# Second expert matrices fetched per slot instead of once

**Profile.** One profiled execution on the slowest core, in us unless ns is written; L12 is line 12 of the kernel. 1 busy time (PEld: TensorE's weight loads), 2 busy tenths in 40 slices (PEclk: granted clock), 3 DMA queues, 4 the chain that ended last, 5 costly groups with the idle time before them and its releaser, 6 DMA issues. The chain is left out here.

```text
span 1308.6 us, 26932 instructions
## 1 busy us (share of the span) xinstructions
PE 1154.8 (88%) x9544; PEld 583.9 (45%) x9544; DVE 964.0 (74%) x1588; ACT 886.7 (68%) x1773; POOL 543.6 (42%) x887
## 2 busy tenths in 40 slices
PE   7969588899999999999999999996991499999995
PEld 4535222332333333333333332321870399999994
DVE  5645698898899999999989999930692266666663
ACT  4655146688788888888888888885660366666662
POOL 3000034455555746656666410200384134444443
PEclk9989588899899999999999999998995699999998
DMA  9996601151141241342421400001994212212210
GB/s 315 308 238 185 139 5 37 38 103 58 55 93 53 70 91 38 86 80 70 87 75 38 75 6 6 10 10 38 279 331 175 65 57 65 72 57 65 64 50 1
DMA packets 97763, 120.54 MB, mean 92 GB/s; under 512 B 30869, under 2 KB 81305, under 8 KB 96414
## 3 DMA queue, kind: packets, MB, share of 16 engines
q1 hardware_dynamic: 91682, 106.20, 30.4%
q0 software_dynamic: 5952, 12.62, 2.9%
HBM read 84.19 MB, written 37.99 MB: 93 GB/s over the span
## 5 line engine op out<-in xcount | busy, mean ns | idle before, releaser
L1154 DVE TENSOR_REDUCE part<-ps_s 128x2 f32<-128x1024 f32 (+2 forms) x576 | 636.5, 1158 | 62.6 <-PE ps_s L1019 41.8
L1116 ACT ACTIVATE pr<-ps_w 128x512 f32<-128x512 f32 (+2 forms) x1152 | 579.0, 578 | 136.6 <-PE ps_w L1044 129.7
L1044 PE MATMUL ps_w<-qh,kh 53*128 53x512 f16 (+3 forms) x1280 | 333.1, 357 | 21.3 <-DMA qh<-mrow 12.6
L1064 PE MATMUL ps_o<-pr,vall 128*32 128x512 f32 (+3 forms) x2560 | 306.4, 552 | 0.3
L1019 PE MATMUL ps_s<-kh,qh 51*128 51x512 f16 (+3 forms) x1280 | 268.9, 363 | 30.6 <-DVE part L1154 21.9
L1044 PEld LDWEIGHTS ps_w<-qh,kh 53*128 53x128 f16 x1280 | 96.8, 95 | 276.7 <-ACT pr L1116 222.9
L1199 POOL TENSOR_SCALAR_AFFINE_SELECT pr<-pr 128x512 f32<-128x512 f32 x128 | 80.3, 638 | 198.7 <-ACT pr L1116 197.9
L1237 POOL TENSOR_SCALAR wst<-wst,ffn 128x256 f32<-128x256 f32 x128 | 118.4, 925 | 100.3 <-ACT pr L1116 98.8
L1846 ACT ACTIVATE ge<-ps,b1c,ffn 128x256 f32<-128x256 f32 x184 | 92.6, 553 | 88.3 <-PE ps L1795 88.3
L1868 DVE SCALAR_TENSOR_TENSOR gp<-ge,ffn,gp 128x512 f16<-128x512 f32 x92 | 70.5, 766 | 98.1 <-ACT gp L1849 98.1
L1795 PE MATMUL ps<-hp,w1p 128*128 128x256 f16 x1104 | 127.9, 277 | 7.1 <-DVE hp L1861 3.7
(11 more groups left out here) (212 smaller groups left out, 1116.0 us busy)
## 6 DMA issues: line engine op xcount, KB each, us to landing
w1p<-in_w_dram SPq DMA_DIRECT2D x8, 1024.0 KB, 7.9
w1p<-in_w SPq DMA_DIRECT2D x8, 1024.0 KB, 10.1
qk_rows<-parts SPq DMA_DIRECT2D x64, 128.0 KB, 2.9
wst<-in_w_dram SPq DMA_DIRECT2D x16, 512.0 KB, 4.4
wst<-in_w SPq DMA_DIRECT2D x16, 512.0 KB, 3.4
w_rows<-parts SPq DMA_DIRECT2D x16, 512.0 KB, 3.3
w2p<-w_rows SPq DMA_DIRECT2D x8, 1024.0 KB
qh<-qk_rows SPq DMA_DIRECT2D x48, 128.0 KB
```

Source lines behind the costliest of these rows:

```text
L1044: mm = nc.tensor.matmul(ps_w[:, bank, n * w:(n + 1) * w], kh[r % 2][row:row + R_ALL, j % 2, kb * P:(kb + 1) * P], qh[r % 2][row:row + R_AL ...
L1064: mm = nc.tensor.matmul(ps_o[HW * j:HW * (j + 1), col:CH], vall[:, b * (S // P) + kb, at:at + HW], pr[:, (r * NS + s) % NPR, j, col:CH], s ...
L1116: nc.scalar.activation(pr[:, gs % NPR, j:j + h, col:CH], ps_w[:, n % NW, 0:h * w].rearrange("p (h q) -> p h q", h=h), ACT.Exp, scale=exp_s ...
L1154: nc.vector.tensor_reduce(into, ps_s[:, at % 2, :, 0:h * n].rearrange("p b (h k) -> p b h k", h=h), AX.X, ALU.max).then_inc(s_read, 1)
```

**Timings so far.**

- median of 3 runs: 1309.88 us (1306.58 to 1313.77)
- profiled execution: 1310.71 us, span 1308.6 us, granted clock 0.937
- busy: PE, DVE, ACT, POOL: 88%, 74%, 68%, 42%
- mixing stage: about 915 to 1004 us of the span
- routing stage: about 1005 to 1022 us
- expert stage: about 1022 us to the end
- DMA share in 1100 to 1200: 0.22, 65 GB/s, PE busy 100 of 100 us
- DMA share in 960 to 970 (mixing): 1.03, 328 GB/s

**Reference program.**

```python
h = _layernorm(x) * (1 + ca) + sa
x = x + ga * attention(h, W_qkv, W_o)            # x: 2 x 2048 x 256, 16 heads
h = _layernorm(x) * (1 + cb) + sb
expert_idx = argmax(h @ Wg + bg)                 # 8 experts
y = gelu(h @ W1[e] + b1[e]) @ W2[e] + b2[e]      # W1: 256 x 1024, W2: 1024 x 256
x = x + gb * (y of the expert chosen)
```

**Patch.** No second matrices are loaded in the mixing stage or after it. In the expert stage the sync queue's load(i) gets one more part: after the rows and the bias column of slot i it waits, from i = 2 on, until down(i-2) is done, and then fetches the 1 MB of slot i's expert into one of two buffers (`w2s`). TensorE waits at down(i) for that buffer alone. The resident `w2p` is still allocated but not filled. A slot whose expert is that of the slot before fetches the matrices again.

```diff
@@ stage_mix, sync engine
-        W2_IN_MIX = 6
-                def load_weights(e):
-
-                    sp.dma_start(g.w2p[:, e, :, :, :].rearrange("p s k n -> p s (k n)"), g.w2_rows[e]
-                                 ).then_inc(g.w2_in, 16)
-                    for e in range(n * W2_IN_MIX // NCH, (n + 1) * W2_IN_MIX // NCH):
-                        load_weights(e)
                 sp.wait_ge(scattered, 16 * NT)
-                for e in range(W2_IN_MIX, E):
-                    load_weights(e)
@@ stage_experts
+        w2s = sb("w2s", [P, 2, 2, FC, D], fp16)
+        w2_in = [sem(f"w2_in{i}") for i in range(2)]
@@ stage_experts, sync engine, load(i)
                     e = sp.value_load(g.expert[0:1, i:i + 1], min_val=0, max_val=E - 1)
                     sp.dma_start(b1c[:, u, :], g.b1_cols[bass.ds(e, 1)].rearrange("a p n -> p (a n)")
                                  ).then_inc(h_in[u], 16)
+                    if i >= 2:
+                        sp.wait_ge(y_done, NB * (i - 1))
+                    sp.dma_start(w2s[:, u, :, :, :], g.w2_rows[bass.ds(e, 1)].rearrange("a p s (k n) -> p (a s) k n", n=D)
+                                 ).then_inc(w2_in[u], 16)
...
                 for u in range(2):
                     sp.wait_ge(h_in[u], 32 * len(range(u, SLOTS, 2)))
+                    sp.wait_ge(w2_in[u], 16 * len(range(u, SLOTS, 2)))
@@ stage_experts, TensorE, down(i)
                     e = pe.value_load(g.expert[0:1, i:i + 1], min_val=0, max_val=E - 1)
+                    pe.wait_ge(w2_in[i % 2], 16 * (i // 2 + 1))
...
-                                                      g.w2p[:, bass.ds(e, 1), w, f, :].rearrange("p a n -> p (a n)"),
+                                                      w2s[:, i % 2, w, f, :],
@@ stage_experts, TensorE, ahead of slot 0
-                pe.wait_ge(g.w2_in, 16 * E)
```

More of the change, by code:

```diff
@@ L1950, in build @@
         g.parts_out = [sem(f"parts_out{i}") for i in range(NPARTS)]
-        g.mix_in, g.w2_in = sem("mix_in"), sem("w2_in")
+        g.mix_in = sem("mix_in")
         g.ones_in = [sem(f"ones_in{i}") for i in range(2)]
@@ L1967, in build @@
             if 2 in stages: stage_attention(nc, g)
-        g.w2p = sb("w2p", [P, E, 2, FC, D], fp16)
         with ExitStack() as mid:
```

**After the run.** New time over old: 1.046, so slower.

The kernel with the change took 1367.99 us (median of 6 runs, 1363.47 to 1375.82), the kernel before 1308.18 us in the same comparison: a ratio of 1.046, 95% interval 1.042 to 1.050, +60 us. The forecast was 1328 us with a range up to 1345 us.

The account below looks back on a forecast made before the run. TensorE was taken to pace the expert stage, where only late rows matter. From 1309.9 us, +20 for late turn-ins, -2 for tail fillers and +1 for the first bias table gave 1329; forecast 1328 us, range 1307 to 1345.

Parts of the forecast that it names:

- What bounds the stage: Expert stage: TensorE's matmuls run without a gap, 11.13 us a slot; only a turn-in waiting for its rows matters.
- How late the rows come: Expert stage: loads need 5.9 to 6.1 us, 5.1 us are left; 20 turn-ins each come about 1 us late.
- The term most off: Expert stage, sync queue: the 1 MB of second matrices needs about 4.1 us from its issue, from 265 GB/s over 4.2 us.
- the sum: Expert stage, in order: 0.2 us wake, 4.1 matrices, 0.9 rows, some 0.7 bias, receipt and scatter: 5.9 to 6.1 us.
- its opposite: Expert stage: transfers interleave or 1 MB moves in 3 us, rows land within 5.1 us: 1306 us; no separate chance given.
- What a late turn-in costs: Expert stage: each late turn-in costs its wait of about 1 us, nothing is won back: +20 us for 20 turn-ins.
- a risk without a price: Expert stage: if TensorE's clock suffers from the gaps, the time is worse than forecast; no size or separate chance given.
- The small terms: Outside the late rows: about -2 us at the tail fillers, +1 us for the first bias table, nothing for the mixing stage.
- the fillers: Before the experts: two loads ahead of the tail fillers go, saving issue time and an earlier landing, about -2 us.

**Why the prediction was wrong.**

**The main cause.** The kernel became 60 us slower because the rows and the bias column of the next slot are issued behind a wait for the down product of the slot before last, and share the DMA engines with the 1 MB of second matrices issued just ahead of them. Only 5.1 us are left from the end of that product to the turn-in, and the bias column lands after 7.2 us (0.17 us to the issue of the matrices, 2.3 us more to its own issue, 4.7 us to land). With the rows issued ahead of the wait and all else kept, the kernel took 1308.9 us and every turn-in was on time. The late wait with no matrices behind it cost 4 to 6 us (ratio 1.003, medians 1315.2 and 1309.2 us), the bytes ahead of the rows with an early start nothing (ratio 0.998), both together 60 us. In numbers of the expert stage, the time from the third turn-in to the last grew by 61.7 us where the forecast had 20. Some 20 of the 42 us missing are waits twice as long as forecast, the other 21 are what a late turn-in costs beyond its wait, for which the forecast had no term.

**What bounds the stage: right.** The forecast said that TensorE paces the expert stage at 11.13 us for a slot and that only a late turn-in can matter. In the trace after, the wait at the turn-in is the one that grows, 20 times, from the fourth slot on, as was forecast.

**How late the rows come: the first step that failed.** The forecast added 0.2 us to wake, 4.1 us for the matrices, 0.9 for the rows and 0.7 for bias, receipt and the scatter beside them, some 6 us, and so a wait of 1 us. Measured were 7.2 us, and 40.5 us of waits in 20 turn-ins, 2.0 us each. The term most off is the one for the matrices. By the median landings they landed 5.3 us after their issue, not 4.1; the rows landed 0.5 us behind them, not 0.9, and the bias column 1.2 us behind the rows, not 0.7. The 4.1 us was the time in which 1 MB had moved in a stretch of the trace before (265 GB/s), and not the time until such a load has landed: started early they needed 5.0 us, issued behind the rows 5.1 us.

From the issue of the matrices to the landing of the bias the sum had 5.7 us; 6.0 us were measured where the same loads stood in the same order but started in another part of the slot (2.24 us between the issues and 3.7 us to land). With the change it is 7.0 us. What the trace shows to differ is the other traffic: after the down product GpSimd sends out the result and fetches the residual rows for the next, 128 KB each, and three of these four transfers start in the same 5 us. They suffer as well: the output scatter lands after 5.3 us instead of 2.7, the gather after 4.0 instead of 2.8. That this traffic makes the extra 1 us is argued, not tested.

**What the turn-in waits for.** The turn-in reads only the rows, but it waits for one semaphore that counts the rows and the bias column, which only the gelu reads. Added up over the twenty late turn-ins, 22.0 of the 40.5 us of waits lie between the landing of the rows and that of the 4 KB column. Neither the forecast nor a run separated the two; that a turn-in waiting for its rows alone would save these 22 us is an estimate from the trace.

**Where the rows wait: in line, as the sum had it, but not because of the queue.** The forecast let the rows and the bias column go out in order behind the matrices, and named as its opposite that the transfers interleave and the rows land within 5.1 us, for 1306 us. The landings are in order: matrices 5.5 us after the down product, rows 6.0, bias 7.2. With the rows in ScalarE's own queue, apart from the matrices, the time stayed at 1369.1 us. The rows needed 5.2 us, and in the slot looked at not one of their packets moved in the first 3.6 us, while 0.93 MB of the matrices did. So the line is not that of one queue; at which point behind the queues it forms is not shown. The Trainium skill says in DMA: Bandwidth & Descriptors, section Queues, rings and completion order, that the queues of SyncE and ScalarE are rings on the same 16 DMA engines, and that a completion count is written only after every earlier write of its engine, across the queues. The trace agrees with the first: 4 KB of bias in another queue needed 5.5 us instead of 1.9. No run here tests the second by itself, since the packets of the rows had themselves come late.

**What a late turn-in costs: more than its wait.** This is the second step that failed. The forecast took each slot to grow by its wait alone, with the clock named only as a risk without a price. The time from the third turn-in to the last grew from 222.7 to 284.4 us, 61.7 us for 20 slots, 3.1 each. Of that 40.5 us are the waits. Then 9.4 us come from the clock: the products of down took 136.2 us in all instead of 126.8, six half down products (24 matmuls each) 4.1 to 4.5 us instead of 2.8, with the granted clock down to 0.5, each after a wait of 1.9 to 3.0 us; five other waits of 2.4 to 3.0 us had no such fall behind them, and no run shows what decides it. The remaining 11.8 us are the restart: from a turn-in to the next up product it is 6.3 us (1130.88 to 1137.20) instead of 5.9 (1104.21 to 1110.10), some 0.4 us, with a gap of 0.2 to 0.3 us ahead of the down product that the profile puts to issue; and from an up product to its turn-in it is 5.4 us besides the wait instead of 5.24 (1110.10 to 1115.34), as the turn-in no longer starts ahead of the modelled end of the up product. Twenty times the two make 11.8 us. The register load that opens a down product stands behind the wait now; that it makes this gap is argued, not tested.

**The small terms: off by 1 us or less.** The forecast took 2 us for the fillers and the issue of the two last matrices, and added 1 us for the first slot. Routing up to the first turn-in fell by 1.1 us. The first slot took 12.6 us instead of 11.8. The forecast that the mixing stage gains nothing from 6 MB less held: 91.3 us instead of 91.5. So there was no gain in stock to pay for the late rows.

**What stays open.** The waits are unequal: with the change they run from 1.1 to 3.0 us, and with an eighth of the bytes or with the wait alone it is the same middle slots that suffer most. The difference lies in the bias column: it landed 5.1 to 5.6 us after its issue in the nine slots that waited more than 2.3 us, and 3.3 to 4.6 us in the others. No run told why. Nor was it tried to start the rows late with the gathers moved elsewhere, or to let the turn-in wait for its rows alone.

**What to carry to other kernels.**

Where one in-order sequencer issues several prefetches, put the one with the nearest deadline first, and let no wait for a buffer that is needed much later stand ahead of it; here the swap of two loads was worth all of the 60 us. Reckon a load's landing with everything that is in flight at that moment, also from other queues, and take it from a row that gives a landing, not from the time in which its bytes move (4.1 us against 5.3 here). Where one semaphore counts several loads, see which of them lands last and who reads it. Where the engine that sets the pace is made to wait, price the restart and a fall of its clock too: here 40 us of waits became 62 us of stage.

**What the runs showed that was not expected.**

- A second hardware queue gave no priority: 257 KB of rows issued from ScalarE landed after 5.2 us, from the sync queue behind the matrices after 4.7 us; as the former were issued some 0.5 us sooner, both landed about 6.0 us behind the down product.
- A 4 KB load with a 1 MB load in flight landed after 3.7 to 5.5 us, alone after 1.9 us.
- 158 GB/s beside 63 GB/s on the DMA engines cost TensorE nothing: 1835 matmuls in 200 us in both.
- With 128 KB left of the 1 MB the late wait still cost 17 us, with nothing left 4 to 6 us. The step from nothing to 128 KB costs 11 to 13 us, the seven eighths above it 43 us (60 less 17). Not all of that step is bytes: the issue of the matrices by itself put the rows and the bias column 0.6 us later.
